# A quantised cross layer and a routed expert layer: the last batch's product 1 and two early gathers moved in the engines' orders

## What was changed

On VectorE and on TensorE "product 1 3" moves from ahead of "place 0" to behind "indices 0". On GpSimd "gather 0" and "gather 1" move ahead of "gate times up 3", "gather 1" thereby also ahead of "residual 2". ScalarE's and the DMA queue's lists stay.

```diff
@@ POOL_ORDER
-    "root 2 2, low 19, low 20, smooth w2 2, deviation 2 1, gap 0, low 21, low 22, low 23, gate times up 3, gather 0, "
-    "residual 2, gather 1, root 2 3, gather 2, deviation 2 2, gather 3, gather 4, smooth w2 3, gather 5, gap 1, "
+    "root 2 2, low 19, low 20, smooth w2 2, deviation 2 1, gap 0, low 21, low 22, low 23, gather 0, gather 1, "
+    "gate times up 3, residual 2, root 2 3, gather 2, deviation 2 2, gather 3, gather 4, smooth w2 3, gather 5, gap 1, "
@@ DVE_ORDER
-    "smoothing 2 2, moments 2 1, smooth a 2, a scales 2, choose 0, w2 scales 2, product 1 3, place 0, list 0, "
-    "table 0, indices 0, product 2 2, w2 columns 3, a columns 3, done 0, moments 2 2, smoothing 2 3, x low 0, "
+    "smoothing 2 2, moments 2 1, smooth a 2, a scales 2, choose 0, w2 scales 2, place 0, list 0, "
+    "table 0, indices 0, product 1 3, product 2 2, w2 columns 3, a columns 3, done 0, moments 2 2, smoothing 2 3, x low 0, "
@@ PE_ORDER
-    "scores 2, rows 2 2, scores 3, x transposed 3, w1 transposed 3, w1 scale row 3, product 1 3, place 0, "
-    "w2 transposed 2, sort 0, table 0, a transposed 2, w2 scale row 2, indices 0, w2 columns 3, product 2 2, "
+    "scores 2, rows 2 2, scores 3, x transposed 3, w1 transposed 3, w1 scale row 3, place 0, "
+    "w2 transposed 2, sort 0, table 0, a transposed 2, w2 scale row 2, indices 0, product 1 3, w2 columns 3, product 2 2, "
```

## What the kernel has to compute

```python
# layer 1, per batch: x = x + expert(layernorm(x), w1, w2)
def smooth_quant_linear(x, w):            # int8 with smoothing
    s  = sqrt(max(amax(|x|, rows)) / max(amax(|w|, rows)))    # one per column
    xs, ws = x / s, w * s
    x_scale, w_scale = rowmax(|xs|) / 127, rowmax(|ws|) / 127
    return round(xs / x_scale) @ round(ws / w_scale).T * x_scale * w_scale.T
h = smooth_quant_linear(layernorm(x), w1)                     # product 1, 512 x 512
a = silu(h[:, :256]) * h[:, 256:]
x = x + smooth_quant_linear(a, w2)                            # product 2, 512 x 512

# layer 2: the best 2 of 8 experts of each token
t = layernorm(x)
weight, expert = top2(softmax(t @ router_w)); weight /= sum(weight)
x = x + sum over the two of weight * ((silu(t @ gate[e]) * (t @ up[e])) @ down[e])
```

## The kernel as it stood

| | |
|---|---|
| median of 3 runs | 382.58 us (381.6 to 385.44) |
| profiled execution: its own time / its span | 381.06 / 379.3 us |
| busy TensorE, VectorE, ScalarE, GpSimd | 321.9, 225.1, 202.9, 244.5 us |
| chain that ended last, by engine | TensorE 33%, GpSimd 22%, issue 17%, VectorE 14%, ScalarE 5%, DMA 4% |
| granted TensorE clock, mean | 0.993 of full speed |

### Its profile

How to read it: one execution, slowest core, us unless ns; L and a number is a source line. 1 busy time by engine, 2 the same in 40 slices (tenths; PEclk the granted TensorE clock), 3 DMA queues, 4 the chain that set the end, 5 groups by cost and what they waited for, 6 DMA issues and landing times.

```text
span 379.3 us, 6450 instructions
## 1 busy us (share of the span) xinstructions
PE 321.9 (85%) x1955; PEld 189.8 (50%) x1955; DVE 225.1 (59%) x515; ACT 202.9 (54%) x382; POOL 244.5 (64%) x271
## 2 busy tenths in 40 slices
PE   4698757877798885679899899999999999999980
PEld 1455435545665652375574455555555555555530
DVE  3588887879899988878678732333333333333320
ACT  1557568888897796139635234444444444444430
POOL 6486697879999971685461472656667746675441
PEclk9999999999999999999999999999999999999997
DMA  7765446745765508147127554557687657786544
GB/s 247 245 264 196 136 163 199 265 147 165 277 258 188 189 35 242 64 167 232 75 31 275 86 144 80 101 99 116 129 137 115 125 95 123 132 137 107 92 55 55
DMA packets 27551, 56.79 MB, mean 150 GB/s; under 512 B 2624, under 2 KB 13888, under 8 KB 25600
## 3 DMA queue, kind: packets, MB, share of 16 engines
q0 software_dynamic: 8736, 20.45, 29.9%
q1 hardware_dynamic: 17968, 35.39, 27.0%
q10 hardware_dynamic: 816, 0.54, 0.5%
HBM read 37.50 MB, written 18.87 MB: 149 GB/s over the span
## 4 chain that ended last, share of the span: by engine, by line
PE 33%; POOL 22%; issue 17%; DVE 14%; ACT 5%; DMA 4%; POOLq 2%; SPq 0%; DVEq 0%; ACTq 0%
PE bank_h L1328 13%; PE bank_q L1349 6%; POOL x L648 4%; POOL w_in L666 3%; POOL out L687 3%; DVE amax L726 3%; PE bank_t L1313 3%; PE bank_q L1194 2%; POOL w_in L619 2%; POOL gu_lo L584 2%; DVE rmax L756 2%; POOLq L682 2%; PE bank_h L1222 2%; ACT xn L1014 2%; DMA stage<-tokens,gather_at 2%
## 5 line engine op out<-in xcount | busy, mean ns | idle before, releaser
L1328 PE MATMUL bank_h<-gu_hi,xT 128*128 x312 | 103.9, 379 | 0.0
L1328 PE MATMUL bank_h<-gu_lo,xT 128*128 x156 | 59.1, 379 | 0.0
L970 DVE SCALAR_TENSOR_TENSOR xT<-bank_t,xT 128x512 f16<-128x512 f32 x39 | 26.8, 689 | 53.9 <-ACT xT L1104 53.8
L1349 PE MATMUL bank_q<-dn_hi,aT 128*128 x156 | 52.6, 379 | 1.7 <-DVE aT L988 1.4
L1328 PEld LDWEIGHTS bank_h<-gu_hi,xT 128*128 128x128 f16 x312 | 30.5, 98 | 29.3 <-issue 0.2
L666 POOL DMA_INDIRECT w_in<-tokens,gather_at x30 | 29.8, 993 | 17.8 <-issue 7.6
L584 POOL TENSOR_TENSOR gu_lo<-stage,gu_hi 128x1024 bf16<-128x1024 f32 x16 | 34.0, 2135 | 7.5 <-ACT gu_hi L1061 7.3
L978 DVE SCALAR_TENSOR_TENSOR gated<-bank_h,gated 128x256 f32<-128x256 f32 x39 | 16.5, 422 | 32.0 <-ACT gated L1111 32.0
L1111 ACT ACTIVATE gated<-bank_h 128x256 f32<-128x256 f32 x39 | 14.9, 383 | 38.0 <-PE bank_h L1328 38.0
L726 DVE TENSOR_REDUCE amax<-bank_t 128x1 f32<-128x512 f32 x48 | 30.8, 684 | 6.6 <-PE bank_t L1194 4.7
L687 POOL DMA_INDIRECT out<-h,scatter_at x17 | 26.9, 1580 | 11.8 <-DMA out<-h,scatter_at 4.5
(11 more groups left out here) (197 smaller groups left out, 704.5 us busy)
## 6 DMA issues: line engine op xcount, KB each, us to landing
stage<-in_L_ffn_gate_proj SPq DMA_DIRECT2D x8, 512.0 KB, 4.2
stage<-in_L_ffn_up_proj SPq DMA_DIRECT2D x8, 512.0 KB, 4.1
stage<-in_L_ffn_down_proj SPq DMA_DIRECT2D x8, 512.0 KB, 4.9
x<-in_x SPq DMA_DIRECT2D x4, 1024.0 KB, 6.3
out<-x SPq DMA_DIRECT2D x4, 1024.0 KB, 4.6
tokens<-xn SPq DMA_DIRECT2D x4, 1024.0 KB, 4.5
x_in<-in_x SPq DMA_DIRECT2D x3, 1024.0 KB, 7.5
w_in<-in_fside_BxS2xS SPq DMA_DIRECT2D x3, 1024.0 KB, 5.6
```

What stands on the lines that cost most here:

```text
L970: dve.scalar_tensor_tensor(out=xT[i % 2][:, 1].rearrange("p c t -> p (c t)"), in0=bank, scalar=X_SCALE, in1=xT[i % 2][:, 0].rearrange("p c ...
L1328: ins = pe.matmul(bank, xT[i % 2][:, part, c], rhs[:, cols], start=(c == 0 and m == 0), stop=(c == C - 1 and m == 2))
L1349: ins = pe.matmul(bank, aT[i % 2][:, part, c], rhs[:, cols], start=(c == 0 and n == 0), stop=(c == FC - 1 and n == 2))
```

## Forecast, written ahead of the run

Bound by a chain through VectorE's queue: product 2 of batch 2 3.1 us late, about 1.8 left after absorption, plus 0.2 for sharing, giving 384.6 us; 8 times in 10 between 381.8 and 388.0.

## Timing with the edit

Slower: a run takes 0.59% more time than it did.

The changed kernel takes 385.18 us (median of 20 runs, 383.91 to 386.37) against 382.92 us before (20 runs, 381.19 to 385.44): ratio 1.0059, 95% interval 1.0042 to 1.0076, so 2.3 us slower. The profiled execution took 385.62 us, its span is 383.9 us, the mean granted clock 0.975. Busy times are TensorE 327.2, VectorE 227.7, ScalarE 203.2, GpSimd 244.8 us.

The account below looks back on a forecast made before the run.

Parts of the forecast that it names:

- What bounds it: Around the change: a chain through VectorE's queue, routing, then batch 2's product 2 at 157.76 us, residual adds, scores, expert matmuls.
- The gain of the routing: VectorE's values step, limited by ScalarE's weights at 141.74 us, moves from 144.26 to 141.75; routing ends 2.5 us earlier, at 155.25.
- VectorE sharing with GpSimd's low parts: VectorE working beside GpSimd's low parts: claimed to add another 0.2 us to the time.
- The price behind the routing: Moved product about 3.3 us, half silu 0.6, copy 1.09, row 0.61; batch 2's product 2 starts near 160.9, 3.1 us late.
- What is absorbed: Early gathers out of the way: 0.7 us at the residual adds, leaving 2.5; 0.76 at TensorE's second early transpose, leaving about 1.8.
- No other use of early gathers: Early gathers gain nothing else, since their transposes stay behind the scores in TensorE's order.
- The strongest other way: Idle time before the late gathers swallows the late start, the routing's 2.5 us survive: 380 us; no separate chance given.
- the rival that the profile offered: From the experiments: TensorE's lower clock, granted 0.80 between 130 and 145 us, makes the 2.3 us loss; no chance given.

## Afterwards

### Why the prediction was right in its outcome, and which of its terms was mis-sized

The prediction was 384.6 us, slower by 2.0 us on 382.58; measured was 385.18 on 382.92, slower by 2.3 us (ratio 1.0059, 1.0042 to 1.0076). The main cause: product 2 of batch 2 started 4.5 us later (26.73 instead of 22.25 us after VectorE's mask step), and the work behind it with it: batch 2's residual adds 3.9 us, the early expert tiles 3.0 us. The 4.5 us have two parts. The moved product takes 3.5 us of VectorE right ahead of product 2, while the routing freed VectorE only 1.5 us earlier: 2.0 us. And ScalarE's list, which the change did not touch, keeps silu of the last batch, which needs the moved product, ahead of the copy of the transposed a and of the scale row that batch 2's product 2 needs: 2.5 us. With silu alone moved behind that row on ScalarE the kernel was at 1.0024 of before instead of 1.0059, 1.3 us back; not all 2.5, since then gate times up of the last batch, ahead of batch 2's residual in GpSimd's list, held the residual in its trace.

- **What bounds it.** Predicted: a chain through VectorE's queue into product 2 of batch 2, the residual adds, the scores and the expert matmuls. So it was: every kernel that brought that product's residual adds 3.9 to 4.1 us later in its trace took 1.006 to 1.010 of before, the one that brought them 3.1 us later 1.002, and the one that brought them 2.1 us later 0.999.
- **The gain of the routing, 2.5 us: the term that was mis-sized.** The prediction let VectorE reach the routing's values step early and wait there only for ScalarE's weights, and it kept 0.2 us at the end for VectorE sharing with GpSimd's low parts (subtractions that leave the low half of each weight tile). No run shows 0.2; that sharing cost 1.9 us. The weights were there at 142.65 us, but the step, 0.18 us long before, came behind one-hots that took 3.30 us, took 1.99 us itself and ended at 144.77, with GpSimd's last low part (142.43 to 144.74). Counted from the mask step, it ended 0.6 us earlier than before. Another 0.7 us came unforeseen at the tile list's last step: 0.98 us before, beside gate times up, and 0.30 after, with GpSimd idle. In all the indices were 1.3 us early instead of 2.5. With zeros written in place of the three subtractions, and TensorE kept busy by filler matmuls, the values step started 2.45 us earlier than before, as forecast, and took 0.18 us; the indices were 3.1 us early, 1.9 more than with the fillers alone, and the kernel came to 0.9991 of before. The trace of before already had the sign: its pair of one-hots beside a low part took 1.85 us, the next pair 0.88.
- **The price behind the routing.** Predicted 3.3 us for the moved product and 2.3 for half a silu, the copy and the row; the trace has 3.5 (157.21 to 160.70) and 2.5 (to 163.17).
- **What is absorbed.** Predicted: 0.7 us at the residual, whose first gather is out of the way, and 0.76 us at the second early gather. Measured 0.5 and 0.9. Without the gathers' move, TensorE waited 0.86 us there again, and the kernel was at 1.0078.
- **No other use of early gathers.** Right, and more: moved alone, they took the kernel to 1.0097, because gate times up and the residual then stand behind the wait for the indices. In the full change this lies hidden: gate times up ended at 162.71 us, and the residual waited until 164.06 for VectorE's late product 2.
- **The strongest other way,** that idle time before the late gathers swallows the delay, did not come: the first late tile's transposes were still 2.9 us late.

That the sum came so close is partly luck, since two things nearly cancel: the routing gave 1.2 us less than forecast, while the trace's delay of 3.0 us at the early tiles showed up as only 2.3 us in the medians. (Its steps were also rounded up on the way: 3.1 us less 0.7 leave 2.4 and not 2.5, and the terms as written add up to 384.4 us.) The same offset shows in the kernel with the subtractions zeroed: 1.45 us late at the third early tile by the traces, yet 0.9991 (0.9968 to 1.0013) of before by the times. It doesn't arise in the tail: from that tile to the end of the span the traces of all seven kernels take 205.2 to 206.6 us, that of before 205.7. The one run profiled before took 1.9 us less than its median, at a granted clock of 0.993 where 34 runs of the same kernel, timed beside the experiments, had 0.970 to 0.990, and may have been ahead of the others here too; that isn't settled by these runs.

The clock was the rival that the profile offered: TensorE, idle for 4.86 us where the product had been, was granted 0.80 between 130 and 145 us. Twenty filler matmuls in that gap brought it to 1.00, and the kernel stayed at 1.0059. The low clock was not far from counting, though: without the fillers TensorE came free for its first sorting step at 146.02 us, just as VectorE had packed the values (145.96); with them it waited 1.83 us for the values. Two limits held the routing at the same point, so the 1.9 us of the sharing came back in a kernel that had the fillers too; the subtractions zeroed without the fillers were not run.

The Trainium skill's page "SBUF — State Buffer", section "Who interferes with whom", says that a VectorE instruction with two SBUF inputs contends with a GpSimd instruction that reads SBUF, and not with one that only writes it. The traces agree on both halves: the same pair of one-hots took 3.30 us beside the subtractions and 0.89 us beside GpSimd's memsets, which only write.

### What to carry to other kernels

When a step moves back in one engine's list, look up who waits for its result on the engines whose lists stay, and what stands behind that waiter: here more of the delay came from batch 2's work queued behind the last batch's silu (2.5 us) than from the moved product itself (2.0 us net of the routing's gain), and with the silu out of the way the next to hold it was gate times up. Pulling a wait forward in an in-order list, as with the gathers, stalls everything behind it (1.0097 of before), so it is harmless only where something else is later still. A gain read from one trace should be checked for what the moved work will now run beside: here VectorE's two-input steps slid under GpSimd's subtractions.

### What the hardware showed that was not expected

- VectorE's one-hot steps (two SBUF inputs, 0.42 us alone) took up to 2.23 us, and a step of 16 elements per partition 1.99 us, while GpSimd subtracted tiles. GpSimd's three subtractions took 6.7 us together where they took 6.4 before. GpSimd's memsets at the same place held VectorE back by nothing that can be seen (0.89 us for two one-hots).
- VectorE's last step of the tile list, a tensor_scalar on 9 elements per partition, took 0.98 us beside GpSimd's gate times up in the kernel before, and 0.30 us in the traces where GpSimd was idle, among them that of the gathers moved alone, with VectorE's list as before.
- After idle times of 4.86 us (the changed kernel) and 4.59 us (gathers moved alone) eight 128x128 transposes on TensorE took 1.94 and 2.31 us at a granted clock of 0.50, against 1.06 to 1.09 us at 1.00: the lower of the two levels, 1.2 GHz, against 2.4 GHz. The wait ahead of a step does not tell alone: before and with the gathers moved alone TensorE waited the same 2.33 and 0.83 us ahead of its first two sorting steps, yet the second took 0.85 us in one trace and 1.45 in the other (granted clock 1.00 and 0.52). The Trainium skill's page "TensorE: Matmul & The Clock Gate", Part 1, has the same two levels and ties them to how busy the engine has been.
